# A transformer layer on eight cores: experts begun with high by high products, GpSimd for up's second half, and four of head 14's block transfers on GpSimd's queue

## The chip, the cores and the metric

The kernel runs on the 8 cores of one Trainium2 chip. Each core works alone on its share (half the queries of one of four sequences). The metric is the device time in microseconds (us) of the slowest core.

## The reference, cut to what matters

```python
xn = layernorm(x)                                   # x: (4, 1024, 256), eps 1e-5
# attention: 16 heads of 128, causal
q, k, v = (heads(xn @ W) for W in (Wq, Wk, Wv))
probs = softmax(mask(q @ k.T * 128 ** -0.5))
attn = (probs @ v) @ Wo
# feed-forward
h = square(relu(xn @ up_w)); shared = h @ down_w    # 256 -> 1024 -> 256
scale = sum(top_2(xn @ gate_w))                     # over 8 logits
y = shared + (xn @ expert_weight) * scale
out = x + attn + layernorm(y) * gamma + beta
```

All of it is float32.

## The kernel before, in words

**Precision.** TensorE multiplies operands of the type fp32r. Each float32 operand is kept as two of them, high (the rounded value) and low (what is left), and a product is three matmuls: high by low, low by high, high by high (the helper `three`, L575 to L579). ScalarE (ACT) makes the high part with a copy (helper `hi`, L752, so all of these show as L753), and VectorE (DVE) or GpSimd (POOL) subtracts to make the low part (on POOL the helper `low`, so L504).

**Order of the work.** One list, `STEPS`, is written out by hand: `PROLOGUE` (L68), `PERIOD` (L93, repeated per head) and `EPILOGUE` (L105). Every engine walks through the same list and does its own part of each step, in that order; nothing on an engine overtakes. A step is (kind, head or half, index, PSUM bank or engine). Steps that matter here:

- `norm`, `root`, `scale`: layernorm of the eight 128-row tiles. Tiles 0 to 3 are the core's own rows, tiles 4 to 7 the others. DVE takes statistics (L883), ACT computes a root by logarithm and exponential (L794, L796), DVE finishes it, and DVE (L917) or ACT (L800) scales a tile.
- `xturn i`: TensorE (PE) turns tile i (four transposes and two tiles for i = 4, 5), ACT makes the high part, DVE the low part (L931, semaphore `s_xtlo`).
- `split`: the high part (ACT) and the low part (DVE or POOL) of a weight: 4 is the expert and gate matrix (`eg`), 5 with index 0 to 3 a quarter of `up`, 6 is `down`, 0 to 3 are the parts of the attention weights of pair 0. After a split of an attention weight POOL also issues the load of the next pair's (L501).
- `expert i` (L644): six matmuls of 264 columns, x tile i by `eg`. They wait for the low part of x (`s_xtlo`) and of `eg` (`s_eglo`). A step `exhigh` is in the code (L637) but not in the list.
- `qk 0 i`, `own` (copies of x parts into another layout, POOL L536 or ACT), `up n i` (L659; 12 matmuls of 256 columns, then a relu on ACT, L821, then a square on DVE, L956), `hid` (high part of the square on ACT, low part on POOL, L540), `down`, `v 0 i`.
- `warm`, and `HOLD` ahead of the list: transposes of the identity matrix, with no use of their result, some after a wait on DVE's chain of small operations.

Limits written into the steps of up: the relu of square j waits for square j - 1 (L820), square j waits for the low part of square j - 2 (L955, `s_hlo`), the high part of `down` comes behind that of the last square on ACT, and `up 1 1` takes PSUM bank 6, which is free when the square of `up 1 0` has been taken (`s_sq`, 5).

**Transfers of blocks.** The probabilities of a head are turned in 32 by 32 blocks by DVE (`flip`, L999), and 16 DMAs of 80 KB carry the blocks between partition groups (`move`, L284). All 16 of heads 0 to 14 are issued by SyncE (SP, L470). Those of head 15 (48 KB) are shared: SP issues 8 (L473) and POOL 8, at the step `moves -1` (L552 to L555). When they have landed, `part n i` makes the high part (ACT) and the low part (POOL, or DVE at L1008 and L1006 for the last two heads), and `pv n i` multiplies with v. `wo n i` multiplies with the output weight, whose high part for the last pair is the step `weights -1 3`.

Of the kernel before, what the change touches and what calls it, by code (L numbers as in the profile page):

```python
# [21 lines left out]
KT = D // P  # L22
# [21 lines left out]
WARM_UP = 26  # L44
HOLD = ((2, 4), (3, 3), (5, 4), (6, 1), (7, 1), (8, 2), (9, 1), (10, 1))
POOL_LO = tuple(range(TAIL))
# [22 lines left out]
    ("norm", 0, 0, None), ("scale", 0, 0, "dve"), ("scale", 0, 1, "dve"), ("root", 0, 1, None), ("scale", 0, 2, "dve"),  # L69
    ("scale", 0, 3, "dve"), ("split", 4, 0, "dve"), ("warm", 0, 0, 1), ("warm", 0, 1, 0), ("xturn", 0, 0, 3), ("xturn", 0, 1, 6),  # L70
    ("xturn", 0, 2, 1), ("xturn", 0, 3, 4), ("warm", 0, 2, 0), ("warm", 0, 3, 5), ("expert", 0, 0, 3), ("split", 0, 0, "pool"),
    ("own", 0, 2, "pool"), ("own", 0, 0, "act"), ("split", 5, 0, "pool"), ("norm", 0, 1, None), ("expert", 0, 1, 4), ("expert", 0, 2, 3),
    ("scale", 0, 7, "dve"), ("scale", 0, 6, "dve"), ("split", 5, 1, "dve"), ("expert", 0, 3, 7), ("scale", 0, 4, "act"),
    ("scale", 0, 5, "act"), ("split", 2, 0, "pool"), ("qk", 0, 2, 6), ("qk", 0, 0, 5), ("own", 0, 3, "pool"), ("xturn", 0, 4, 4),
    ("xturn", 0, 5, 1), ("split", 5, 2, "dve"), ("split", 5, 3, "pool"), ("up", 0, 0, 3), ("up", 0, 1, 7), ("own", 0, 1, "pool"),
    ("hid", 0, 0, None), ("qk", 0, 1, 1), ("up", 0, 2, 5), ("hid", 0, 1, None), ("hid", 0, 2, None), ("up", 0, 3, 3), ("hid", 0, 3, None),
    ("split", 6, 0, "pool"), ("v", 0, 0, 4), ("up", 1, 0, 6), ("v", 0, 1, 7), ("exp", 0, 0, None), ("scores", 0, 0, None),
# [30 lines left out]
    ("flip", -1, 1, None), ("pv", -3, 1, None), ("scores", -1, 3, None), ("pv", -3, 2, None),  # L108
    ("exp", -1, 2, None), ("flip", -1, 2, None), ("pv", -3, 3, None), ("part", -3, 4, None), ("part", -3, 5, None),
    ("exp", -1, 3, None), ("flip", -1, 3, None), ("moves", -1, 0, None), ("v", -1, 2, 4), ("pv", -3, 4, None), ("wo", -4, 1, 0),  # L110
    ("pv", -3, 5, None), ("pv", -3, 6, None), ("out", -3, 0, None), ("part", -2, 0, None), ("part", -2, 1, None), ("v", -1, 3, 1),
    ("part", -2, 2, None), ("turn", -1, 0, 7), ("turn", -1, 1, 5), ("wo", -3, 0, 3), ("part", -2, 3, None), ("pv", -2, 0, None),
# [43 lines left out]
def begun(i):  # L156
    return any(step[:3] == ("exhigh", 0, i) for step in STEPS)
# [7 lines left out]
def layer_kernel(nc, x, x_own, w, up_w, down_w, eg_w, causal, gamma, beta, out):  # L165
    with ExitStack() as ctx:  # L166
# [3 lines left out]
        def sem(name):  # L170
            return ctx.enter_context(nc.semaphore(name))
# [78 lines left out]
        s_turned = sem("last_head_turned")  # L250
        s_last_by_sp, s_last_by_pool = sem("last_blocks_moved_by_sp"), sem("last_blocks_moved_by_pool")
        s_ptlo_pool = sem("pT_lo_made_by_pool")
# [38 lines left out]

        def wait_last_blocks(engine):

            engine.wait_ge(s_flip, 4 * (HEADS - 1) + 3)
            engine.wait_ge(s_pv, pv_count(HEADS - 3, TAIL))

# [58 lines left out]
        def wait_moved(engine, n):  # L355

            if n == HEADS - 1:
                engine.wait_ge(s_last_by_sp, 8 * GROUPS * GROUPS)
                engine.wait_ge(s_last_by_pool, 8 * GROUPS * GROUPS)
            else:  # L360
                engine.wait_ge(s_moved[n % 2], 16 * GROUPS * GROUPS * (n // 2 + 1))

# [28 lines left out]
        def pv_count(n, kt):  # L391
            return (TAIL + 1) * n + kt + 1
# [45 lines left out]
        def _(sp):  # L438
# [18 lines left out]
            for n in range(HEADS - 1):  # L457

                sp.wait_ge(s_flip, 4 * n + 4)
                if n == 0:  # L460
                    sp.wait_ge(s_ex, QT)
                    sp.wait_ge(s_up, 8)
                    sp.wait_ge(s_qk, 3)
                    wait_own(sp)
                elif n == 1:
                    sp.wait_ge(s_dn, QT)
                else:
                    sp.wait_ge(s_pv, pv_count(n - 2, TAIL))
                for m in range(GROUPS * GROUPS):
                    sp.dma_start(*move(n, m)).then_inc(s_moved[n % 2], 16)  # L470
            wait_last_blocks(sp)
            for m in range(0, GROUPS * GROUPS, 2):
                sp.dma_start(*move(HEADS - 1, m)).then_inc(s_last_by_sp, 16)  # L473
            for i in range(1, QT):
# [8 lines left out]
        def _(pool):  # L483
# [29 lines left out]

            pool.wait_ge(s_xn, sum(step[0] == "scale" and step[2] < QT and step[3] == "dve" for step in STEPS))
            for kind, n, i, where in STEPS:
# [49 lines left out]

        @block.tensor
        def _(pe):
# [25 lines left out]
            for kind, n, i, where in STEPS:  # L593
                if kind == "warm":
                    for _ in range(where):
                        pe.transpose(bank(0, 0, P), ident[:, :], ident[:, :])  # L596
# [47 lines left out]
                elif kind == "expert":  # L644
                    b = expert_bank(i, where)
                    if not begun(i):
                        take(b)
                    pe.wait_ge(s_xtlo, i + 1)
                    pe.wait_ge(s_eglo, 1)
                    for k in range(KT):  # L650
                        high, low = (t[:, k, i * P:(i + 1) * P] for t in (xq_hi, xq_lo))
                        if begun(i):
                            pe.matmul(bank(b, 0, GW), low, eg_hi[:, k, :], start=False, stop=False)
                            mm = pe.matmul(bank(b, 0, GW), high, eg_lo[:, k, :], start=False, stop=k == KT - 1)
                        else:
                            mm = three(bank(b, 0, GW), (high, low), (eg_hi[:, k, :], eg_lo[:, k, :]), k == 0, k == KT - 1)
                    mm.then_inc(s_ex, 1)
# [91 lines left out]
        def _(act):  # L749
# [5 lines left out]
            for kind, n, i, where in STEPS:  # L755
# [114 lines left out]
        def _(dve):  # L870
# [21 lines left out]
            for kind, n, i, where in STEPS:  # L892
# [199 lines left out]
```

## Time and profile before

| | us |
|---|---|
| median of 3 runs (lowest, highest) | 293.74 (293.05, 296.2) |
| the profiled execution | 293.44 |
| its slowest core, first to last instruction (core 2) | 291.6 |
| spans of the 8 cores | 290.3 to 291.6 |
| PE busy on core 2 | 285.2 (98%) |
| DVE, ACT, POOL busy | 219.8, 187.7, 172.4 |

The profiled execution's time stands 1.8 us above the span of its slowest core. PE, PEld, DVE, ACT, POOL and SP are the engines (PEld loads PE's weights); a name followed by q is an engine's sequencer. The granted TensorE clock is 0.997 to 1.000 of full speed on all cores.

### The profile page before, as it was taken

To read this page: it belongs to the slowest core of one execution; us is meant where nothing else is said; L and a number is where in the kernel's file an instruction comes from. 1 tells how busy PE (TensorE), PEld (TensorE's weight loads), DVE (VectorE), ACT (ScalarE), POOL (GpSimd) and SP (SyncE) were. 2 spreads that over 40 slices of the span, in tenths; PEclk is the share of its full clock that TensorE was granted. 3 is DMA by queue.
4 is the path that set the end of the run, shared out by engine and by line. 5 is a ranking of instruction groups with operands and counts; after the bars stand their busy time and mean duration, and the time that the engine had idled before them with its cause. 6 is when DMAs were issued, how large, how long until landed. Compare 5 with 4: busy or idle time off the path is not lost.

```text
span 291.6 us, 5476 instructions; the slowest of 8 cores (290.3 to 291.6 us)
## 1 busy us (share of the span) xinstructions
PE 285.2 (98%) x1805; PEld 259.4 (89%) x1805; DVE 219.8 (75%) x491; ACT 187.7 (64%) x392; POOL 172.4 (59%) x192
## 2 busy tenths in 40 slices
PE   7999999999999999999999999999999999999895
PEld 7989998898989898989898998989898989899894
DVE  4894663687789687868787787778776878587694
ACT  2687656547857575767657775858485847577562
POOL 1477829637577957195828683667548553647511
PEclk9999999999999999999999999999999999999999
DMA  6969223606463637263724454374625351515511
GB/s 191 233 168 133 19 73 89 165 0 158 128 155 84 152 91 179 59 146 97 160 84 124 130 137 116 76 178 115 141 67 148 84 134 36 125 42 141 139 30 72
DMA packets 25468, 33.54 MB, mean 115 GB/s; under 512 B 4832, under 2 KB 21856, under 8 KB 25312
## 3 DMA queue, kind: packets, MB, share of 16 engines
q1 hardware_dynamic: 22944, 25.45, 34.2%
q0 software_dynamic: 2496, 7.74, 12.0%
q8 instruction: 15, 0.25, 0.4%
q14 instruction: 13, 0.11, 0.2%
HBM read 12.20 MB, written 0.52 MB: 44 GB/s over the span
## 4 chain that ended last, share of the span: by engine, by line
PE 90%; SPq 4%; DVE 1%; issue 1%; DMA 1%; ACT 1%; DVEq 0%; POOL 0%; POOLq 0%; ACTq 0%
PE ps L578 85%; SPq L470 4%; PE ps L587 2%; PE ps L727 2%; DMA xq_eg_or_moved<-blocks_or_down_raw 1%; PE ps L592 1%; PE ps L604 1%; DVE acc_y L1029 1%; ACT up_or_pT L753 0%; ACT prob_or_up_raw L840 0%; DVE up_or_pT L1008 0%; DVE blocks_or_down_raw L999 0%; DVE up_or_pT L1006 0%; PE ps L596 0%; DVEq L166 0%
## 5 line engine op out<-in xcount | busy, mean ns | idle before, releaser
L504 POOL TENSOR_TENSOR w_lo<-w_raw_or_others,w_hi 128x512 fp32r<-128x512 f32 x32 | 41.6, 1301 | 37.3 <-ACT w_hi L753 37.2
L504 POOL TENSOR_TENSOR up_or_pT<-xq_eg_or_moved,up_or_pT 128x512 fp32r<-128x512 f32 (+2 forms) x42 | 41.9, 1020 | 33.9 <-ACT up_or_pT L753 33.7
L840 ACT ACTIVATE prob_or_up_raw<-ps,neg_max 128x256 f32<-128x256 f32 (+1 forms) x64 | 50.5, 789 | 14.0 <-DVE neg_max L985 13.8
L985 DVE CUSTOM_DVE_ANT_0 ps<-ps,mask 128x256 f32<-128x256 f32 (+1 forms) x64 | 52.3, 836 | 6.2 <-PE ps L578 5.2
L504 POOL TENSOR_TENSOR up_or_pT<-down_or_moved,up_or_pT 128x512 fp32r<-128x512 f32 (+2 forms) x42 | 42.1, 1015 | 18.5 <-ACT up_or_pT L753 18.3
L753 ACT ACTIVATE qk_hi<-ps 128x512 fp32r<-128x512 f32 x48 | 28.3, 596 | 25.6 <-PE ps L578 24.3
L939 DVE TENSOR_TENSOR qk_lo<-ps,qk_hi 128x512 fp32r<-128x512 f32 x32 | 22.1, 690 | 26.1 <-ACT qk_hi L753 26.0
L578 PE MATMUL ps<-w_lo,xT_hi 128*128 128x256 f32 x128 | 37.4, 292 | 0.0
L578 PE MATMUL ps<-xT_hi,w_hi 128*128 128x512 f32 x92 | 36.4, 395 | 0.0
L578 PE MATMUL ps<-w_hi,xT_lo 128*128 128x256 f32 x128 | 36.3, 284 | 0.0
L578 PE MATMUL ps<-xT_hi,w_lo 128*128 128x512 f32 x92 | 36.2, 394 | 0.0
L578 PE MATMUL ps<-xT_lo,w_hi 128*128 128x512 f32 x92 | 36.2, 394 | 0.0
L578 PE MATMUL ps<-w_hi,xT_hi 128*128 128x256 f32 x128 | 36.0, 281 | 0.0
L578 PE MATMUL ps<-qk_hi,qk_lo 128*128 128x512 f32 (+1 forms) x96 | 34.3, 358 | 0.0
L578 PE MATMUL ps<-qk_hi 128*128 128x512 f32 (+1 forms) x96 | 34.2, 357 | 0.0
L578 PE MATMUL ps<-qk_lo,qk_hi 128*128 128x512 f32 (+1 forms) x96 | 34.2, 356 | 0.0
L753 ACT ACTIVATE up_or_pT<-xq_eg_or_moved 128x512 fp32r<-128x512 f32 (+2 forms) x48 | 23.5, 521 | 14.6 <-PE ps L578 11.1
L999 DVE STREAM_TRANSPOSE blocks_or_down_raw<-prob_or_up_raw 128x512 f32<-128x512 f32 (+1 forms) x48 | 27.6, 604 | 6.8 <-ACT prob_or_up_raw L840 5.3
L578 PE MATMUL ps<-up_or_pT,v_or_hidden 128*128 128x256 f32 (+7 forms) x156 | 29.9, 318 | 1.4 <-DVE up_or_pT L1008 0.8
L753 ACT ACTIVATE up_or_pT<-down_or_moved 128x384 fp32r<-128x384 f32 (+2 forms) x46 | 22.4, 517 | 13.1 <-PE ps L578 11.7
L578 PE MATMUL ps<-up_or_pT,v 128*128 128x512 f32 (+5 forms) x144 | 29.7, 326 | 0.0
L999 DVE STREAM_TRANSPOSE blocks_or_relu<-prob_or_up_raw 128x512 f32<-128x512 f32 (+1 forms) x46 | 26.3, 599 | 4.4 <-ACT prob_or_up_raw L840 4.4
(122 smaller groups left out, 647.2 us busy)
## 6 DMA issues: line engine op xcount, KB each, us to landing
xq_eg_or_moved<-blocks_or_down_raw SPq DMA_DIRECT2D x128, 80.0 KB, 2.5
down_or_moved<-blocks_or_relu SPq DMA_DIRECT2D x112, 80.0 KB, 2.1
w_raw_or_others<-w POOLq DMA_DIRECT2D x28, 256.0 KB, 3.8
w_raw_or_others<-w SPq DMA_DIRECT2D x4, 256.0 KB, 7.4
prob_or_up_raw<-up_w SPq DMA_DIRECT2D x2, 512.0 KB, 8.8
blocks_or_down_raw<-down_w SPq DMA_DIRECT2D x1, 1024.0 KB, 5.4
acc_y<-x_own SPq DMA_DIRECT2D x2, 256.0 KB, 3.6
w_raw_or_others<-x SPq DMA_DIRECT2D x2, 256.0 KB, 6.2
```

The source lines that it names most:

```text
L470: sp.dma_start(*move(n, m)).then_inc(s_moved[n % 2], 16)
L504: return pool.tensor_tensor(dst, raw, high.bitcast(F32), ALU.subtract)
L578: mm = pe.matmul(dst, w_parts[a], m_parts[c], start=first and i == 0, stop=final and i == 2)
L587: pe.transpose(bank(0, 0, P), ident[:, :], ident[:, :])
L592: pe.transpose(bank(0, 0, P), ident[:, :], ident[:, :])
L604: mm = pe.transpose(bank(where, (k * len(tiles) + a) * P, P), xn_tile(t)[:, k * P:(k + 1) * P], ident[:, :])
L727: mm = pe.matmul(bank(pieces[-1][0], OWN - queries, queries), v[:, h], moved_of(n, i + a)[:, 0, GROUPS - queries // GROUP:, :], start=Fals ...
L753: return act.activation(dst, src, ACT.Copy, scale=scale)
L840: act.activation(prob_at(i), sc_cols(i), ACT.Exp, bias=neg_max[:, at:at + 1], scale=-1.0, accum_out=prob_sum[:, at:at + 1]).then_inc(s_exp, 1)
L939: ins = dve.tensor_tensor(qk_out(n, i, qk_lo), qk_in(n, i, where), h, ALU.subtract)
L985: dve.tensor_tensor_reduce(out=sc_cols(i), in0=sc_cols(i), in1=mask[:, S - 2 * P * (i + 1):S], scale=1.0, scalar=MASKED, op0=ALU.add, op1= ...
L999: ins = dve.transpose(blocks_of(n, gs, i), keys)
```

## The change

The expert steps are split: `exhigh i` does the two high by high matmuls of each tile, and `expert i` the other four, first low x by high `eg`, then high x by low `eg`. The low part of `eg` goes from DVE to POOL, and its high part on ACT moves behind those of x tiles 0 and 1. The low part of up's third quarter goes from DVE to POOL. On POOL, the attention weight split 2 and the copies `own 3` and `own 1` move behind up's splits. ACT's and DVE's parts of `qk 0 0` become a step of their own, `halves`, after `up 0 0`. The statistics of tiles 4 to 7 move ahead of the reading of expert 0. `HOLD` loses its last two entries and both `warm` steps with a count go; three `hold` steps with five transposes come in between. POOL issues transfers 12 to 15 of head 14 at a new step `moves -2`, SP the first 12. The step `weights -1 3` moves behind `part -1 1`. Some PSUM banks change.

```diff
+MOVES_BY_POOL = ((),) * (HEADS - 2) + (tuple(range(12, 16)), tuple(range(1, 16, 2)))
-HOLD = ((2, 4), (3, 3), (5, 4), (6, 1), (7, 1), (8, 2), (9, 1), (10, 1))
+HOLD = ((2, 4), (3, 3), (5, 4), (6, 1), (7, 1), (8, 2))
 PROLOGUE = [
...
-    ("scale", 0, 3, "dve"), ("split", 4, 0, "dve"), ("warm", 0, 0, 1), ("warm", 0, 1, 0), ("xturn", 0, 0, 3), ("xturn", 0, 1, 6),
-    ("xturn", 0, 2, 1), ("xturn", 0, 3, 4), ("warm", 0, 2, 0), ("warm", 0, 3, 5), ("expert", 0, 0, 3), ("split", 0, 0, "pool"),
-    ("own", 0, 2, "pool"), ("own", 0, 0, "act"), ("split", 5, 0, "pool"), ("norm", 0, 1, None), ("expert", 0, 1, 4), ("expert", 0, 2, 3),
-    ("scale", 0, 7, "dve"), ("scale", 0, 6, "dve"), ("split", 5, 1, "dve"), ("expert", 0, 3, 7), ("scale", 0, 4, "act"),
-    ("scale", 0, 5, "act"), ("split", 2, 0, "pool"), ("qk", 0, 2, 6), ("qk", 0, 0, 5), ("own", 0, 3, "pool"), ("xturn", 0, 4, 4),
-    ("xturn", 0, 5, 1), ("split", 5, 2, "dve"), ("split", 5, 3, "pool"), ("up", 0, 0, 3), ("up", 0, 1, 7), ("own", 0, 1, "pool"),
-    ("hid", 0, 0, None), ("qk", 0, 1, 1), ("up", 0, 2, 5), ("hid", 0, 1, None), ("hid", 0, 2, None), ("up", 0, 3, 3), ("hid", 0, 3, None),
+    ("scale", 0, 3, "dve"), ("xturn", 0, 0, 3), ("xturn", 0, 1, 6), ("hold", 9, 0, 1), ("hold", 10, 0, 2), ("split", 4, 0, "pool"),
+    ("xturn", 0, 2, 1), ("xturn", 0, 3, 4), ("hold", 10, 1, 2), ("exhigh", 0, 0, 5), ("exhigh", 0, 1, 7), ("exhigh", 0, 2, 0),
+    ("exhigh", 0, 3, 3), ("split", 0, 0, "pool"), ("own", 0, 2, "pool"),
+    ("own", 0, 0, "act"), ("split", 5, 0, "pool"), ("norm", 0, 1, None), ("expert", 0, 0, None), ("root", 0, 2, None), ("scale", 0, 7, "dve"),
+    ("scale", 0, 6, "dve"), ("expert", 0, 1, None), ("split", 5, 1, "dve"), ("expert", 0, 2, None), ("expert", 0, 3, None), ("scale", 0, 4, "act"),
+    ("scale", 0, 5, "act"), ("qk", 0, 2, 6), ("qk", 0, 0, 1), ("xturn", 0, 4, 4), ("xturn", 0, 5, 5),
+    ("split", 5, 2, "pool"), ("split", 5, 3, "pool"), ("up", 0, 0, 7), ("halves", 0, 0, 1), ("up", 0, 1, 0), ("own", 0, 3, "pool"),
+    ("own", 0, 1, "pool"), ("split", 2, 0, "pool"),
+    ("hid", 0, 0, None), ("qk", 0, 1, 4), ("up", 0, 2, 5), ("hid", 0, 1, None), ("hid", 0, 2, None), ("up", 0, 3, 3), ("hid", 0, 3, None),
...
 EPILOGUE = [
...
-    ("exp", -1, 2, None), ("flip", -1, 2, None), ("pv", -3, 3, None), ("part", -3, 4, None), ("part", -3, 5, None),
+    ("exp", -1, 2, None), ("flip", -1, 2, None), ("pv", -3, 3, None), ("part", -3, 4, None), ("part", -3, 5, None), ("moves", -2, 0, None),
...
-    ("part", -2, 4, None), ("pv", -2, 1, None), ("part", -2, 5, None), ("pv", -2, 2, None), ("wo", -3, 1, 2), ("weights", -1, 3, None),
-    ("part", -1, 0, 7), ("pv", -2, 3, None), ("pv", -2, 4, None), ("part", -1, 1, 5), ("pv", -2, 5, None), ("pv", -2, 6, None),
+    ("part", -2, 4, None), ("pv", -2, 1, None), ("part", -2, 5, None), ("pv", -2, 2, None), ("wo", -3, 1, 2),
+    ("part", -1, 0, 7), ("pv", -2, 3, None), ("pv", -2, 4, None), ("part", -1, 1, 5), ("weights", -1, 3, None), ("pv", -2, 5, None), ("pv", -2, 6, None),
...
                 for m in range(GROUPS * GROUPS):
-                    sp.dma_start(*move(n, m)).then_inc(s_moved[n % 2], 16)
+                    if m not in MOVES_BY_POOL[n]:
+                        sp.dma_start(*move(n, m)).then_inc(s_moved[n % 2], 16)
...
-            pool.wait_ge(s_xn, sum(step[0] == "scale" and step[2] < QT and step[3] == "dve" for step in STEPS))
             for kind, n, i, where in STEPS:
...
                 elif kind == "moves":
-                    wait_last_blocks(pool)
-                    for m in range(1, GROUPS * GROUPS, 2):
-                        pool.dma_start(*move(n, m)).then_inc(s_last_by_pool, 16)
+                    wait_late_blocks(pool, n)
+                    for m in MOVES_BY_POOL[n]:
+                        pool.dma_start(*move(n, m)).then_inc(s_by_pool[n % 2], 16)
...
                 elif kind == "expert":
...
+                    own = slice(i * P, (i + 1) * P)
                     pe.wait_ge(s_xtlo, i + 1)
+                    for k in range(KT):
+                        pe.matmul(bank(b, 0, GW), xq_lo[:, k, own], eg_hi[:, k, :], start=False, stop=False)
                     pe.wait_ge(s_eglo, 1)
                     for k in range(KT):
+                        mm = pe.matmul(bank(b, 0, GW), xq_hi[:, k, own], eg_lo[:, k, :], start=False, stop=k == KT - 1)
```

## Rows read from the trace of the kernel before

**Rows 1.** Waits of PE on core 2: total us, times, longest

```profile
PE ps L578 <- DVE up_or_pT L1008: 0.8, 1, 0.8
...
PE ps L578 <- DVE up_or_pT L1006: 0.6, 1, 0.6
```

**Rows 2.** Spans and granted clock of the cores

```profile
core 0: 291.3 us, clock 0.999
```

**Rows 3.** Timeline of PE and PEld, 6 to 21 us: start, us busy, operation

```profile
6.83 2.02 PE L592 MATMUL ps<-ident 128*128 128x128 f32 x17
...
8.80 1.09 PE L604 MATMUL ps<-ident,acc_y 128*128 128x128 f32 x8
...
10.45 3.40 PE L578 MATMUL ps<-xq_eg_or_moved 128*128 128x264 f32 x24
...
11.39 2.24 PEld L578 LDWEIGHTS ps<-xq_eg_or_moved 128*128 128x128 f32 x18 [0.19 <-DVE xq_eg_or_moved L931]
...
17.32 3.09 PE L578 MATMUL ps<-xq_eg_or_moved,up_or_pT 128*128 128x256 f32 x24
```

**Rows 4.** Timeline of ACT, 7 to 31 us

```profile
7.61 0.63 ACT L753 ACTIVATE xq_eg_or_moved<-v_tail_or_eg_raw 128x528 fp32r<-128x528 f32 x1
9.22 1.21 ACT L753 ACTIVATE xq_eg_or_moved<-ps 128x256 fp32r<-128x256 f32 x4 [0.98 <-PE ps L604]
...
17.85 1.08 ACT L753 ACTIVATE xT_hi<-ps 128x512 fp32r<-128x512 f32 x2
18.80 1.16 ACT L753 ACTIVATE up_or_pT<-prob_or_up_raw 128x512 fp32r<-128x512 f32 x2
...
27.77 1.90 ACT L753 ACTIVATE down_or_moved<-blocks_or_down_raw 128x2048 fp32r<-128x2048 f32 x1
...
30.04 0.59 ACT L821 ACTIVATE blocks_or_relu<-ps 128x512 f32<-128x512 f32 x1
```

**Rows 5.** Timeline of POOL, 17 to 25 us

```profile
17.07 1.48 POOL L504 TENSOR_TENSOR w_lo<-w_raw_or_others,w_hi 128x512 fp32r<-128x512 f32 x1 [1.74 <-ACT w_hi L753]
18.85 0.57 POOL L501 DMA_DIRECT2D w_raw_or_others<-w  x1 [0.31 <-POOL w_lo L504]
19.42 0.62 POOL L536 CAST xT_lo<-xq_eg_or_moved 128x512 fp32r<-128x512 f32 x1
20.05 1.29 POOL L504 TENSOR_TENSOR up_or_pT<-prob_or_up_raw,up_or_pT 128x512 fp32r<-128x512 f32 x1
...
23.23 1.29 POOL L504 TENSOR_TENSOR v_or_hidden<-blocks_or_relu,v_or_hidden 128x512 fp32r<-128x512 f32 x1 [0.88 <-ACT v_or_hidden L753]
```

**Rows 6.** Timeline of DVE, 20 to 32 us

```profile
20.11 1.78 DVE L921 TENSOR_TENSOR up_or_pT<-prob_or_up_raw,up_or_pT 128x512 fp32r<-128x512 f32 x1
...
30.79 0.68 DVE L956 SCALAR_TENSOR_TENSOR blocks_or_relu<-ps,blocks_or_relu 128x512 f32<-128x512 f32 x1
```

**Rows 7.** Timeline of PEld, 31 to 33 us: the weight loads of up 1 1

```profile
31.59 1.49 PEld L578 LDWEIGHTS ps<-xq_eg_or_moved,up_or_pT 128*128 128x128 f32 x12
```

**Rows 8.** The chain that ended last, 268 to 279 us: start, us, what

```profile
268.75 0.60 SPq L470
...
271.31 2.92 DMA xq_eg_or_moved<-blocks_or_down_raw
...
275.76 2.81 PE ps L578 x15
278.65 0.40 ACT w_hi L753
```

**Rows 9.** Timeline of POOL, 267 to 278 us

```profile
267.99 1.46 POOL L504 TENSOR_TENSOR up_or_pT<-down_or_moved,up_or_pT 128x256 fp32r<-128x256 f32 x2 [0.70 <-ACT up_or_pT L753]
272.86 4.28 POOL L555 DMA_DIRECT2D down_or_moved<-blocks_or_relu x8 [3.41 <-PE ps L727]
```

**Rows 10.** DMA issues by queue: KB each, median us from issue to landing

```profile
down_or_moved<-blocks_or_relu SPq DMA_DIRECT2D x8, 48.0 KB, 2.4
down_or_moved<-blocks_or_relu POOLq DMA_DIRECT2D x8, 48.0 KB, 2.1
```

More of the change, by code:

```diff
@@ L250, in layer_kernel @@
         s_turned = sem("last_head_turned")
-        s_last_by_sp, s_last_by_pool = sem("last_blocks_moved_by_sp"), sem("last_blocks_moved_by_pool")
+        s_last_by_sp = sem("last_blocks_moved_by_sp")
+        s_by_pool = [sem("blocks_moved0_by_pool"), sem("blocks_moved1_by_pool")]
         s_ptlo_pool = sem("pT_lo_made_by_pool")
@@ L290, in move, with wait_late_blocks @@
             return target[:, :, a, seen], source[:, :, b, seen]
-        def wait_last_blocks(engine):
-            engine.wait_ge(s_flip, 4 * (HEADS - 1) + 3)
-            engine.wait_ge(s_pv, pv_count(HEADS - 3, TAIL))
+        def wait_late_blocks(engine, n):
+            engine.wait_ge(s_flip, 4 * n + (3 if n == HEADS - 1 else 4))
+            engine.wait_ge(s_pv, pv_count(n - 2, TAIL))
         def qk_out(h, u, parts):
@@ L355, in wait_moved @@
         def wait_moved(engine, n):
+            by_pool = len(MOVES_BY_POOL[n])
             if n == HEADS - 1:
-                engine.wait_ge(s_last_by_sp, 8 * GROUPS * GROUPS)
-                engine.wait_ge(s_last_by_pool, 8 * GROUPS * GROUPS)
-            else:
-                engine.wait_ge(s_moved[n % 2], 16 * GROUPS * GROUPS * (n // 2 + 1))
+                engine.wait_ge(s_last_by_sp, 16 * (GROUPS * GROUPS - by_pool))
+            else:
+                engine.wait_ge(s_moved[n % 2], 16 * (GROUPS * GROUPS * (n // 2 + 1) - by_pool))
+            if by_pool:
+                engine.wait_ge(s_by_pool[n % 2], 16 * by_pool)
         def qk_count(n, i):
@@ L469, in _ @@
                 for m in range(GROUPS * GROUPS):
-                    sp.dma_start(*move(n, m)).then_inc(s_moved[n % 2], 16)
-            wait_last_blocks(sp)
-            for m in range(0, GROUPS * GROUPS, 2):
-                sp.dma_start(*move(HEADS - 1, m)).then_inc(s_last_by_sp, 16)
+                    if m not in MOVES_BY_POOL[n]:
+                        sp.dma_start(*move(n, m)).then_inc(s_moved[n % 2], 16)
+            wait_late_blocks(sp, HEADS - 1)
+            for m in range(GROUPS * GROUPS):
+                if m not in MOVES_BY_POOL[HEADS - 1]:
+                    sp.dma_start(*move(HEADS - 1, m)).then_inc(s_last_by_sp, 16)
             for i in range(1, QT):
@@ L594, in _ @@
                 if kind == "warm":
+                    for _ in range(where):
+                        pe.transpose(bank(0, 0, P), ident[:, :], ident[:, :])
+                elif kind == "hold":
+                    pe.wait_ge(s_dve, n)
                     for _ in range(where):
@@ L645, in _ @@
                     b = expert_bank(i, where)
-                    if not begun(i):
-                        take(b)
+                    own = slice(i * P, (i + 1) * P)
                     pe.wait_ge(s_xtlo, i + 1)
+                    for k in range(KT):
+                        pe.matmul(bank(b, 0, GW), xq_lo[:, k, own], eg_hi[:, k, :], start=False, stop=False)
                     pe.wait_ge(s_eglo, 1)
                     for k in range(KT):
[L651 to L656, printed above, removed]
+                        mm = pe.matmul(bank(b, 0, GW), xq_hi[:, k, own], eg_lo[:, k, :], start=False, stop=k == KT - 1)
                     mm.then_inc(s_ex, 1)
@@ L800, in _ @@
                     act.activation(xn_tile(i), x_tile(i), ACT.Identity, bias=offset[:, i:i + 1], scale=rstd[:, i:i + 1]).then_inc(s_xn_act, 1)
-                elif kind == "qk":
+                elif kind == "halves" or kind == "qk" and (n, i) != (0, 0):
                     act.wait_ge(s_qk, qk_count(n, i))
@@ L906, in _ @@
                 elif kind == "root":
-                    deviations_with_act(dve, link, 1)
+                    deviations_with_act(dve, link, i)
                 elif kind == "norm":
@@ L914, in _ @@
                     half_of_variance(dve, link, 2)
-                    deviations_with_act(dve, link, 2)
                 elif kind == "scale" and where == "dve":
@@ L932, in _ @@
                                       x_out(i, (xq_hi, xT_hi)).bitcast(F32), ALU.subtract).then_inc(s_xtlo, 1)
-                elif kind == "qk":
+                elif kind == "halves" or kind == "qk" and (n, i) != (0, 0):
                     dve.wait_ge(s_qkhi, qk_count(n, i))
```

## The prediction

> **What bounds the kernel now.** I read the page first (PE busy 98% of the span), then PE's waits: on core 2 two waits behind the first microseconds, 0.8 and 0.6 us [rows 1], both in the last 20 us. Between the first expert and 274 us the view shows no wait of PE at all. So nothing in the middle can be gained, and an edit pays only where PE does no useful work: ahead of the first expert, and at those two waits. The same view of the other seven cores lacks the 0.8 us; core 0 ends at 291.3 us without it [rows 2]. As the slowest core counts, that wait is worth 0.3 us at most.
>
> A dense PE can still have no slack. I looked for the releases that come last: the first weight load of `up 1 1` is at 31.59 us [rows 7], and the square that frees its bank runs from 30.79 and ends at 31.47 [rows 6]. Between DVE's ends and the loads of PE that wait for them lies about 0.1 us throughout, so here PE and the chain of squares arrive together. Whatever PE wins earlier is lost here unless this chain comes earlier too, and whatever delays the chain is added to the time in full, as all work behind is dense.
>
> **The start, on PE.** Before, 17 transposes of HOLD start at 6.83 and the 8 of `xturn` at 8.80 [rows 3], one per 0.109 us. Experts start at 10.45 and `qk 0 2` follows them at 13.57 (18 loads from 11.39 at a pitch of 0.121) [rows 3]. After: 15 transposes, so `xturn 0` is loaded at 8.36. ACT started 0.53 us after such a load (9.22 against 8.69), so the high parts of tiles 0 and 1 start at 8.9 and 9.2. Only then comes the high part of `eg`, which before started at 7.61 and took 0.63 [rows 4]: now 9.5 to 10.1. The high by high products need it and start at 10.2: 8 x 0.121 gives 11.2. POOL's low part of `eg` starts at 10.2 too. POOL takes 1.29 for 512 columns [rows 5], so 1.33 for 528: to 11.5. PE does expert 0's first two products, waits to 11.6, and does the other 14: 13.3. Gain on PE: 0.25 us (0 to 0.8, if `eg` were no wait at all). `qk 0 2` also needs POOL's low part of split 0, now behind `eg`: 11.5 + 1.3 = 12.8, in time. The statistics of tiles 4 to 7 end before ACT's root of them, which stays behind the load of up's first half (12.4), so the scales of these tiles end near 15.1 (DVE) and 15.6 (ACT), ahead of `xturn 4` at 16.0. `up 0 0` then starts 0.35 earlier, near 17.0 (17.32 before [rows 3]): 0.1 of it is a wait for a scale that goes.
>
> **The start, on POOL.** The low part of up's third quarter costs DVE 1.78 us at 20.11, and its end at 21.88 holds back square 0 and the third `up` [rows 6]. That goes. But look at what now stands on POOL ahead of the low part of square 0 (`hid 0 0`), which started at 23.23 after 0.88 us of idle time [rows 5]. ACT makes the high part of up's third quarter behind those of x tiles 4 to 7 in both orders: with `xturn 5` done its second one starts near 17.25, +0.54 by the pitch of the two in [rows 4], then 0.6: 18.4 (before, its two quarters ran from 18.80). From 18.5 POOL has, back to back:
>
> - up's quarters 3 and 4: 2 x 1.23 (start to start, 20.05 to 21.28) = 2.46
> - `own 3` and `own 1`: 2 x 0.62 [rows 5] = 1.24
> - the low part of split 2: 1.28, then 0.31 and the issue of its next load, 0.57 [rows 5] = 2.16
>
> That is 5.86, so `hid 0 0` starts at 24.3 and ends at 25.6, against 24.52 before: 1.1 us later. Its predecessors are not late: relu 0 follows up's high parts at 18.9, so square 0 is ready by 20.2 and its high part by 21.8. Before, split 2 and `own 3` (17.07 to 20.04 [rows 5]) filled POOL's wait for up's high parts; now POOL stands idle from about 15.6 to 18.5 and pays for them afterwards.
>
> From the end of `hid 0 0` to `up 1 1` the chain is serial, and the same in both kernels: square 2, its high part, relu 3, square 3, its high part, the high part of `down` (1.90 at 27.77), of `v 0 0`, relu 4 (30.04) [rows 4], square 4 (30.79) [rows 6]: 31.59 - 24.52 = 7.07. After: 25.6 + 7.07 = 32.7. PE would be there at 31.3, so it stands for 1.4 us, and goes on 1.1 us later than before. The low part of `down` on POOL, the flips and the exponentials behind are later by the same 1.1, so nothing is late twice. Bounds: without POOL's queue the chain is ready 1.1 earlier than before and PE keeps its 0.3 (-0.3); if ACT gets to up's high parts 0.3 later than I have it, +1.4. I take +1.1, since each duration has its row.
>
> The removed start wait of POOL (`s_xn`) costs and brings nothing: its first step waits for the high part of `eg`, which is later.
>
> **The end: four transfers.** Before, SP's twelfth issue starts at 268.75 and its sixteenth lands at 271.31 + 2.92 = 274.23; PE starts with `pv 14 0` 1.53 later, at 275.76 [rows 8], having been ready at 274.94. The other cores' last landing is at 272.0 to 273.2 and in time. After, POOL issues four behind its part of head 13, which ends at 269.45; its issues are 4.28 / 8 = 0.535 apart [rows 9] and land 2.1 after their start [rows 10]. The unknown is the lag of the first one: 0.31 behind a subtraction [rows 5], 0.94 in `moves` of head 15, where both waits ended at 271.92 and the first issue stands at 272.86 [rows 9]. With 0.31 the fourth starts at 271.4 and lands at 273.5: PE could start at 275.0, no loss. With 0.94 it lands at 274.1: every core stands 0.7 us. These bounds on the slowest core: -0.3 (core 2 falls to the level of core 0) and +0.4. I take 0.45, the nearer in kind being an instruction behind another: 273.65, a wait of 0.2 on each core, net -0.1.
>
> By the Trainium skill (DMA: Bandwidth & Descriptors, Latency and other measured facts) the first byte comes after about 1 us where GpSimd issues and after about 0.6 where SyncE does. That speaks against the move; by it the four would land 0.4 later, and the rival of late transfers below would hold. The trace shows the other sign: 2.1 us on POOL against 2.4 on SP for the same 48 KB [rows 10].
>
> **The end: the weight's high part.** ACT's 0.63 us at 278.65 holds back `part 15 0` until 279.19, which could start at about 279.0 [rows 8]. So the second wait shrinks by 0.15 to 0.2. In exchange POOL gets the high part at 280.6 and its low part ends at 281.9, when `wo 14 0` is due near 281.95: a wait of 0.1 may come back. Net -0.1 (-0.2 to +0.3).
>
> **Sum.** 293.44 (the profiled execution, 0.3 below the median shown) + 1.1 - 0.1 - 0.1 = 294.3 us. That is +0.3%, no change by a measurement of this kernel, which tells about 1%.
>
> **The rivals.**
>
> - *PE keeps its lead* (27%). If POOL reaches `hid 0 0` by 23.2, the chain is no later than before; at best PE keeps 0.3, and 0.3 and 0.1 come at the end: 292.7 us. For it: DVE's 1.78 us goes, squares 0 and 1 come 2 us earlier, and before POOL had 0.88 us of slack there. Against: the five steps above need 5.86 us in 4.7.
> - *The chain is late, but less* is inside the forecast (55%, own range 293.8 to 294.9).
> - *POOL's transfers hold every core* (12%). Place: `pv 14 0`; price 0.7 in place of a wait of 0.2, with the lag of 0.94, and it decides from a landing later than 273.4. With the 1.1 of the start: 294.9, and 295.4 if POOL's queue is 0.3 later too. Slower than before. For it: the only first issue of that kind lagged 0.94. Against: there POOL had been idle for 3.41 us [rows 9].
> - *The clock falls* (4%) in the new wait of 1.4 us behind a start with three fewer transposes: what takes 1 us at 2.4 GHz takes 2 at 1.2, so 3 us of work at the lower level add 3: 297 or later. Against: the clock stayed at its upper level, 0.999 and above, with waits of 0.8 and 0.6 us in the last 20 us [rows 1, 2].
> - 2% for what I don't see.
>
> Faster by over 1% (290.8) would need more than all idle time that I found: 3%. Slower by over 1% (296.7): 5%. Within: 92%. Range for 8 in 10: from the first rival's 292.5 to the third's 295.6.
>
> **What would show it.** A PE wait of about 1.4 us near 31 to 33 us, ended by DVE's square (L956); POOL's third low part of `up` starting near 18.5 and `hid 0 0` near 24.3; experts through at 13.3; at the end a wait at `pv 14 0` of 0 to 0.3 us and the one on L1006 at 0.4. Wrong if POOL starts `hid 0 0` before 23.5, or if PE has no wait near 32 us.

## The result and the profile after

The changed kernel takes 1.0044 of the time of the kernel before (95% interval 1.0028 to 1.0060). With the median of 24 runs of the kernel before, 293.54 us, this is 294.8 us: 1.3 us slower, and within what I called no change. Forecast were 294.3 us and a ratio of 1.003. In 10 of the 24 runs of the changed kernel, and in every run of e8 further down, some cores had a granted clock of about 0.90 or less, in the profiled one cores 2 and 3 (0.902), so the ratio is that of the other 14, and everything below is read from the six cores at full clock, for which core 6 stands.

Spans and granted clock of the cores, after:

```profile
core 0: 292.6 us, clock 1.000
...
core 5: 293.1 us, clock 1.000
core 6: 292.7 us, clock 1.000
```

Waits of PE on core 6, after (us in total, times, longest). L594 is the wait for the identity matrix in the first microseconds, which both kernels have:

```profile
PE ps L594 <- POOL ident L515: 1.5, 1, 1.5
PE ps L585 <- DVE blocks_or_relu L962: 1.4, 1, 1.4
PE ps L585 <- DVE up_or_pT L1012: 0.5, 1, 0.5
PE ps L653 <- ACT xq_eg_or_moved L760: 0.2, 1, 0.2
```

The wait of 1.4 us for the square (L962, before L956) is new; there was no such wait in [rows 1]. All six cores have it, at 1.4 to 1.5. The wait that core 2 alone had before `pv 14 0` (0.8 in [rows 1]) stands on none of the six, and the one at `part 15 0` went from 0.6 to 0.5.

Timeline of POOL on core 6, after (start, us busy, operation, in brackets the idle time before it); it answers to [rows 5]:

```profile
10.42 1.34 POOL L512 TENSOR_TENSOR xq_eg_or_moved<-v_tail_or_eg_raw,xq_eg_or_moved 128x528 fp32r<-128x528 f32 x1 [8.26 <-ACT xq_eg_or_moved L760]
...
18.73 2.55 POOL L512 TENSOR_TENSOR up_or_pT<-prob_or_up_raw,up_or_pT 128x512 fp32r<-128x512 f32 x2 [2.80 <-ACT up_or_pT L760]
21.22 0.62 POOL L543 CAST xT_lo<-xq_eg_or_moved 128x512 fp32r<-128x512 f32 x1
21.78 0.62 POOL L543 CAST xT_hi<-xq_eg_or_moved 128x512 fp32r<-128x512 f32 x1
22.35 1.29 POOL L512 TENSOR_TENSOR w_lo<-w_raw_or_others,w_hi 128x512 fp32r<-128x512 f32 x1
23.95 0.57 POOL L509 DMA_DIRECT2D w_raw_or_others<-w  x1 [0.31 <-POOL w_lo L512]
24.55 2.54 POOL L512 TENSOR_TENSOR v_or_hidden<-blocks_or_relu,v_or_hidden 128x512 fp32r<-128x512 f32 x2
```

Before its two subtractions for `up` POOL stands idle for 2.80 us. Then six operations follow without a gap but the 0.31 ahead of the load, and `hid 0 0` (24.55) comes last: 5.82 us after 18.73. On DVE and PE the same lateness shows, in order of time, square 0, the third square, then the weight load of `up 1 1`:

```profile
19.94 0.68 DVE L962 SCALAR_TENSOR_TENSOR blocks_or_relu<-ps,blocks_or_relu 128x512 f32<-128x512 f32 x1
...
25.95 0.69 DVE L962 SCALAR_TENSOR_TENSOR blocks_or_relu<-ps,blocks_or_relu 128x512 f32<-128x512 f32 x1 [2.77 <-POOL v_or_hidden L512]
```

```profile
32.85 1.25 PEld L585 LDWEIGHTS ps<-xq_eg_or_moved,up_or_pT 128*128 128x128 f32 x10 [1.58 <-DVE blocks_or_relu L962]
```

DVE stands idle for 2.77 us ahead of the third square, and what ends it is POOL's low part of square 0. `up 1 1` stands at 32.85, against 31.59 in [rows 7]. At the end, POOL on core 6, which answers to [rows 9]:

```profile
269.32 1.46 POOL L512 TENSOR_TENSOR up_or_pT<-down_or_moved,up_or_pT 128x256 fp32r<-128x256 f32 x2 [0.70 <-ACT up_or_pT L760]
270.73 2.17 POOL L562 DMA_DIRECT2D xq_eg_or_moved<-blocks_or_down_raw  x4
273.81 4.21 POOL L562 DMA_DIRECT2D down_or_moved<-blocks_or_relu  x8 [0.91 <-PE ps L734]
```

The first of the four issues has no idle time before it. ACT takes the blocks at 274.40, and no wait of PE comes of it:

```profile
274.40 1.15 ACT L760 ACTIVATE up_or_pT<-xq_eg_or_moved 128x512 fp32r<-128x512 f32 x2 [0.56 <-DMA xq_eg_or_moved<-blocks_or_down_raw]
```

### The profile page after: what moved, and what is told of

The parts are those of the page before. It is cut to its first block, busy times and chain, and to the rows that moved or that the text cites. A ratio compares the mean times of both kernels' runs of the same rounds, so it can differ in the third digit from the quotient of the medians.

```text
span 308.3 us, 5472 instructions; the slowest of 8 cores (291.9 to 308.3 us)
## 1 busy us (share of the span) xinstructions
PE 301.9 (98%) x1802; PEld 275.9 (89%) x1802; DVE 218.5 (71%) x489; ACT 189.8 (62%) x392; POOL 176.1 (57%) x198
## 4 chain that ended last, share of the span: by engine, by line
PE 92%; DMA 3%; DVE 1%; SPq 1%; ACT 1%; issue 1%; DVEq 0%; ACTq 0%
PE ps L585 89%; DMA prob_or_up_raw<-up_w 3%; PE ps L734 2%; DVE acc_y L1035 1%; PE ps L615 0%; SPq L451 0%; ACT up_or_pT L760 0%; PE ps L708 0%; SPq L446 0%; DVE up_or_pT L1012 0%; ACT w_raw_or_others L807 0%; DVEq L169 0%; SPq L448 0%; SPq L447 0%; DVE up_or_pT L1014 0%
## 5 line engine op out<-in xcount | busy, mean ns | idle before, releaser
L585 PE MATMUL ps<-w_lo,xT_hi 128*128 128x256 f32 x128 | 38.8, 303 | 0.0
L585 PE MATMUL ps<-xT_hi,w_hi 128*128 128x512 f32 x92 | 38.3, 416 | 0.0
L585 PE MATMUL ps<-xT_hi,w_lo 128*128 128x512 f32 x92 | 38.3, 416 | 0.0
L585 PE MATMUL ps<-xT_lo,w_hi 128*128 128x512 f32 x92 | 38.2, 416 | 0.0
L585 PE MATMUL ps<-w_hi,xT_lo 128*128 128x256 f32 x128 | 37.6, 293 | 0.0
L585 PE MATMUL ps<-w_hi,xT_hi 128*128 128x256 f32 x128 | 37.5, 293 | 0.0
L585 PE MATMUL ps<-qk_hi,qk_lo 128*128 128x512 f32 (+1 forms) x96 | 35.9, 374 | 0.0
L585 PE MATMUL ps<-qk_lo,qk_hi 128*128 128x512 f32 (+1 forms) x96 | 35.9, 374 | 0.0
L585 PE MATMUL ps<-qk_hi 128*128 128x512 f32 (+1 forms) x96 | 35.9, 374 | 0.0
L585 PE MATMUL ps<-up_or_pT,v 128*128 128x512 f32 (+5 forms) x144 | 31.5, 341 | 0.0
```

The costliest lines, as they stand in the source:

```text
L585: mm = pe.matmul(dst, w_parts[a], m_parts[c], start=first and i == 0, stop=final and i == 2)
```

## The experiments

Each ratio is to the kernel before, timed in turn with the experiment. Three questions: does the start alone cost the 1.3 us, is it POOL's order, and what does the end do by itself?

### The two halves by themselves (e1, e2)

e1 is the changed kernel with the `EPILOGUE` of before and no `moves -2`; e2 is the opposite, the kernel before with the changed end.

```diff
 e1, against the changed kernel
-MOVES_BY_POOL = ((),) * (HEADS - 2) + (tuple(range(12, 16)), tuple(range(1, 16, 2)))
+MOVES_BY_POOL = ((),) * (HEADS - 1) + (tuple(range(1, 16, 2)),)
```

> The change's start with the end of before. My theory (POOL's queue makes hid 0 0 late, the chain of squares hands that to PE): all of the loss is here, ratio to before 1.004 to 1.006, PE waits 1.4 to 1.6 us for a DVE square (L962) at 33 us, spans 1.2 to 1.5 us above those of before. Rival (the transfers on POOL or the moved weight cost it): ratio 1.000 to 1.001, because this kernel has neither.

Measured: 1.0055 (1.0037 to 1.0072), with the wait for the square at 1.4 to 1.5 us on six cores (0.6 and 0.5 on cores 4 and 5, whose granted clock was 0.989 and 0.990). The start alone gives the loss. Cores 0 and 6 also stood 0.6 and 0.8 us at `pv 14 0`, where SP's last transfer landed 2.62 and 2.86 us after its issue.

> The start of before with the change's end. My theory: 0.998 to 1.000 (no wait at pv 14 0 on any core, the wait on part 15 0 about 0.1 us shorter, given back at wo 14 0 by a wait of 0.1); PE without a wait at 32 us. Rival (the end costs it): 1.002 or more, with a longer PE wait behind 270 us.

Measured: 1.0039 (1.0024 to 1.0054). My theory missed. All eight cores stand 0.6 to 1.2 us at `pv 14 0`, a wait that the changed kernel, with the same end, does not have. Waits of PE on core 6 of e2 (L1014 is the part of head 14, L1012 that of head 15):

```profile
PE ps L584 <- DVE up_or_pT L1014: 1.2, 1, 1.2
PE ps L584 <- DVE up_or_pT L1012: 0.5, 1, 0.5
```

So the two halves do not add: +0.5% and +0.4% apart, +0.4% together.

### POOL's order (e3, e7, e4)

e3 takes two steps out of POOL's queue ahead of `hid 0 0`; e7 does the reverse to the kernel before, with nothing else of the change.

```diff
 e3, against the changed kernel
-    ("scale", 0, 5, "act"), ("qk", 0, 2, 6), ...
+    ("scale", 0, 5, "act"), ("split", 2, 0, "pool"), ("own", 0, 3, "pool"), ("qk", 0, 2, 6), ...
-    ... ("up", 0, 1, 0), ("own", 0, 3, "pool"), ("own", 0, 1, "pool"), ("split", 2, 0, "pool"),
+    ... ("up", 0, 1, 0), ("own", 0, 1, "pool"),
```

> The changed kernel with split 2 and own 3 back ahead of qk 0 2, where POOL idled for 3.8 us. My theory: hid 0 0 starts on POOL 2 us earlier or more (23.3 or before), the PE wait of 1.5 us at 33 us goes altogether, PE keeps the 0.3 us that it wins ahead of up 1 1: ratio 0.997 to 1.000. Rival (the chain of squares is late for ACT's or DVE's sake, as by the later high parts of up): the wait shrinks by less than 0.5 us, ratio 1.003 or more.

Measured: 1.0015 (1.0005 to 1.0026). The wait for the square is gone on all cores, and by the two ratios 0.9 of the 1.3 us with it. It gained less than expected, and the waits of PE on core 6 say why:

```profile
PE ps L585 <- DVE xT_lo L937: 0.6, 1, 0.6
PE ps L585 <- DVE up_or_pT L1012: 0.5, 1, 0.5
PE ps L653 <- ACT xq_eg_or_moved L760: 0.2, 1, 0.2
```

PE now waits for the low parts of x tiles 4 and 5, on five cores. They are late because DVE's subtraction for up's second quarter now runs beside POOL's for split 2. The same operation on DVE in e3 (core 6, POOL busy from 16.62) and in the changed kernel (core 6, POOL idle):

```profile
16.99 1.46 DVE L927 TENSOR_TENSOR up_or_pT<-prob_or_up_raw,up_or_pT 128x512 fp32r<-128x512 f32 x1
```

```profile
16.75 0.67 DVE L927 TENSOR_TENSOR up_or_pT<-prob_or_up_raw,up_or_pT 128x512 fp32r<-128x512 f32 x1
```

1.46 us against 0.67. The Trainium skill (GPSIMD Engine Reference, Key points) says that GpSimd shares its interfaces to SBUF with VectorE, and that instructions of VectorE with two inputs in SBUF suffer from it; the trace agrees for this one, which has two such inputs. On the three other cores (1, 5 and 7) DVE's subtraction started 0.05 to 0.3 us ahead of POOL's. There DVE's took its 0.67 us, POOL's 1.52 to 1.77 in place of 1.28, and PE does not wait for the low parts: who starts second pays. POOL's late order thus had a merit that I had not counted: it leaves DVE alone.

e7 is the kernel before with those two steps moved late:

```diff
-    ("scale", 0, 5, "act"), ("split", 2, 0, "pool"), ("qk", 0, 2, 6), ("qk", 0, 0, 5), ("own", 0, 3, "pool"), ...
+    ("scale", 0, 5, "act"), ("qk", 0, 2, 6), ("qk", 0, 0, 5), ...
-    ("up", 0, 1, 7), ("own", 0, 1, "pool"),
+    ("up", 0, 1, 7), ("own", 0, 3, "pool"), ("own", 0, 1, "pool"), ("split", 2, 0, "pool"),
```

> The kernel before with only split 2 and own 3 moved behind own 1, as the change has them. My theory (POOL's order ahead of hid 0 0 is the whole of the start's loss): up's fourth quarter starts at 19.9, then own 3, own 1, split 2 and its load are 4.2 us, hid 0 0 starts near 24.6 in place of 23.2, the squares are 1.4 us later, PE waits 1.2 to 1.5 us at up 1 1, ratio 1.004 to 1.006. Rival (only the third quarter on POOL makes the queue too long): below 1.001.

Measured: 1.0041 (1.0027 to 1.0054). A wait for the square of 1.2 to 1.3 us on all cores, as on core 0:

```profile
PE ps L578 <- DVE blocks_or_relu L956: 1.2, 1, 1.2
PE ps L578 <- DVE up_or_pT L1006: 0.6, 1, 0.6
```

The weight load of `up 1 1` starts at a median of 32.98 us over the cores, against 32.95 in the changed kernel and 31.55 before. The order of two steps is enough for the whole loss of the start. The steps move on every engine that has a part in them, so ACT's high part of split 2 moved too, but POOL has no idle time for it (core 0); the queue that is longer is POOL's. Experts in two passes, `eg` on POOL and the smaller `HOLD` aren't needed for it.

e4 gives up's third quarter back to DVE in the changed kernel (`("split", 5, 2, "dve")`).

> The changed kernel with the low part of up's third quarter back on DVE. My theory: POOL's queue ahead of hid 0 0 is shorter by that one subtraction, 1.23 us, and the PE wait at 33 us by as much: 0.2 to 0.5 us left, ratio 1.000 to 1.002. Rival (DVE is what makes the squares late, so its relief was worth having): square 0 comes later and the wait stays at 1.5 us or grows, ratio 1.004 or more.

Measured: 1.0049 (1.0032 to 1.0065), the wait for the square still 1.1 to 1.3 us on six cores (0.3 and 0.4 on cores 6 and 7, whose granted clock was 0.990 and 0.988). A miss. I had taken 1.23 us off POOL's queue and forgotten what starts it. POOL on core 0 of e4:

```profile
18.61 1.28 POOL L512 TENSOR_TENSOR up_or_pT<-prob_or_up_raw,up_or_pT 128x512 fp32r<-128x512 f32 x1 [3.47 <-ACT up_or_pT L760]
19.85 1.07 POOL L543 CAST xT_lo<-xq_eg_or_moved 128x512 fp32r<-128x512 f32 x1
20.86 0.61 POOL L543 CAST xT_hi<-xq_eg_or_moved 128x512 fp32r<-128x512 f32 x1
...
23.63 2.54 POOL L512 TENSOR_TENSOR v_or_hidden<-blocks_or_relu,v_or_hidden 128x512 fp32r<-128x512 f32 x2
```

The remaining subtraction waits for the fourth high part of `up`, which ACT makes some 0.5 us behind the third, and the copy beside DVE's subtraction takes 1.07 us in place of 0.62. From the 1.23 us taken off, 0.5 and 0.45 go, and 0.3 remains.

### Better orders (e8, e11)

Both put split 2 and `own 3` ahead still, behind up's second quarter in the list; e8 also moves `eg`'s high part on ACT ahead of those of x tiles 0 and 1.

```diff
 e11, against e3
-    ("split", 5, 1, "dve"), ("expert", 0, 2, None), ... ("scale", 0, 5, "act"), ("split", 2, 0, "pool"), ("own", 0, 3, "pool"), ...
+    ("split", 5, 1, "dve"), ("split", 2, 0, "pool"), ("own", 0, 3, "pool"), ("expert", 0, 2, None), ... ("scale", 0, 5, "act"), ...
```

> The changed kernel with split 2 and own 3 behind up's second quarter, and the high part of eg on ACT ahead of x tiles 0 and 1. My theory: no wait at 33 us, none on xT_lo (0.6 in e3), PE through its start 0.5 to 0.8 us earlier than before where the inputs are in time: ratio 0.996 to 0.999. Rival (the scales of tiles 4 to 7 bound the start, whatever stands in front): PE waits for them ahead of xturn 4 and the ratio is that of e3, 1.000 to 1.002.

e8 gave no ratio that can be compared. The trace of core 6, whose clock was full, shows no wait for the square, and new ones, for the scaling of the tiles:

```profile
PE ps L615 <- DVE acc_y L923: 1.1, 1, 1.1
PE ps L615 <- DVE w_raw_or_others L923: 0.7, 1, 0.7
```

Most of the first is not of the order: on this core its own part of x landed late, and DVE stood idle for it for 1.12 us; core 0, where that was 0.18, waits 0.2 in place of 1.1. The second is the scaling of tile 5 beside POOL, as in e11 below.

> The changed kernel with split 2 and own 3 directly behind up's second quarter in the list (e8 without the moved high part of eg). Theory: the wait of 1.4 us at DVE's square is gone, as in e3 and e8; the wait for the low part of x tiles 4 and 5 that e3 had (0.6 us) falls to 0.3 to 0.6, since the scales of these tiles come late, and the start gains little over the kernel before; ratio 1.000 to 1.002 (293.5 to 294.1 us). Rival (POOL's earlier split 2 holds up's first low parts and so up 0 0): a new wait of PE behind 17 us that ends with POOL's subtraction, ratio over 1.003.

Measured: 1.0032 (1.0019 to 1.0045), not below e3's, against my expectation; no wait for the square on any core. The new loss is at the transposes of tile 5. They start 0.11 to 0.13 us behind the end of DVE's last scaling on all eight cores, and stand 1.0 to 1.6 us behind those of tile 4, against 0.56 to 0.60 in e3 and the changed kernel. DVE scales two tiles, on core 0 of e11 (first) and of the changed kernel:

```profile
14.90 1.76 DVE L923 TENSOR_SCALAR w_raw_or_others<-w_raw_or_others,moments,rstd 128x256 f32<-128x256 f32 x2
```

```profile
15.52 0.72 DVE L923 TENSOR_SCALAR w_raw_or_others<-w_raw_or_others,moments,rstd 128x256 f32<-128x256 f32 x2
```

and POOL on core 0 of e11:

```profile
15.23 1.28 POOL L512 TENSOR_TENSOR w_lo<-w_raw_or_others,w_hi 128x512 fp32r<-128x512 f32 x1 [0.25 <-ACT w_hi L760]
```

So it is once more POOL beside DVE. In e3 a part of the scaling already falls beside POOL's subtraction for `up` (1.2 to 1.9 us for the two tiles), but is done before PE gets there. With split 2 directly behind, it takes 1.8 to 3.1 us, and PE waits. The rival had named POOL's work beside DVE and was right in kind; only its place was another. ACT, which makes the high part of split 2 ahead of its own two scalings here, starts these 0.16 us behind DVE's (0.12 in e3) and is done earlier than DVE (16.14 against 16.66 us, core 0), so PE does not wait for it at tile 5. How much of the step from 1.0015 to 1.0032 is this loss stays open: the intervals overlap, and on five cores of e11 `up`'s load also landed later than in e3, which moved DVE's scaling with it, as on some cores of the changed kernel. None of my orders beats the kernel before.

### The end, part by part (e5, e6, e9, e10)

e5 is e2 with `weights -1 3` in its old place, so the kernel before with the four transfers alone. e6 is the kernel before with only that step moved behind `part -1 1`.

> The kernel before with only the four transfers of head 14 on POOL. Theory I (the four transfers are behind the loss of e2: the 8 KB load of instructions crosses the last of them, one of its 16 packets starts only when that load ends, and it lands 2.6 us or more after its issue): ratio 1.003 to 1.005, a PE wait of 0.6 to 1.2 us at pv 14 0 on most cores. Theory II (the moved weight is behind it): 0.999 to 1.001 and no such wait beyond what the kernel before has on one core.

Measured: 1.0037 (1.0022 to 1.0051), 0.6 to 0.9 us at `pv 14 0` on all eight cores. The transfers are e2's loss.

> The kernel before with only the step weights -1 3 behind part -1 1. Both its effects are small by my working (the wait on part 15 0 shorter by 0.1, a wait of 0.1 at wo 14 0): 0.999 to 1.001. If the moved weight is behind the loss of e2: 1.003 or more.

Measured: 1.0007 (0.9998 to 1.0016); the wait at `part 15 0` went from 0.6 to 0.5. Nothing, as forecast.

Why do four transfers cost 0.6 us in e5 and nothing in the changed kernel? The fourth lands 2.68 us after its issue in e5 (271.42 to 274.10, core 0) and 1.96 in the changed kernel (272.36 to 274.32, core 6). What the DMA engines carried in 1.4 us from about that issue on, first e5 (core 0, 271.4 to 272.8), then the changed kernel (core 6, 272.3 to 273.7; the issue rows say KB each and median us to landing):

```profile
q0 software_dynamic: 84, 0.24, 67.6%
q14 instruction: 1, 0.01, 2.6%
...
xq_eg_or_moved<-blocks_or_down_raw POOLq DMA_DIRECT2D x2, 80.0 KB, 2.3
```

```profile
q0 software_dynamic: 84, 0.24, 65.7%
...
xq_eg_or_moved<-blocks_or_down_raw POOLq DMA_DIRECT2D x2, 80.0 KB, 2.0
```

In e5 an 8 KB packet of code falls in between. On all 16 cores of e2 and e5 one data packet of the fourth transfer starts within 0.01 us of that packet's end (in e5, core 0: code from 272.59 to 273.17, the data packet at 273.17, its neighbours at 272.77), so it waited for it, and the transfer lands 2.63 to 3.25 us after its issue. On the six cores of the changed kernel and on all of e3 and e10 the code packet starts 0.04 to 0.24 us behind the start of the last data packet, and the transfers land after 1.94 to 2.16. In the kernel before, core 2 had two code packets across the last of SP's transfers, the 2.92 in [rows 8]; the seven others took 2.07 to 2.09.

e9 tests that: e5 with 24 waits on POOL at its start that are satisfied already, so the same work with code in other places. e10 is the changed kernel with 4.

```diff
             link(pool.memset(mask[:, 0:S - 2 * P], 0.0))
+            for _ in range(24):
+                pool.wait_ge(s_pool, 1)
```

> The kernel before with the four transfers on POOL alone (as in e5), and 24 waits on POOL at its start, for a semaphore that its memset has raised already. They do no work; they only place all later instructions of POOL's stream 24 further along. Theory A (the 8 KB instruction packet that crosses the fourth transfer is a load of POOL's own stream: in the two kernels that collide it starts 1.13 to 1.19 us after POOL's fourth issue on most cores, in the changed kernel and e3 1.5 to 1.6, whatever the other engines do): the packet moves ahead of the fourth transfer, the fourth lands 1.95 to 2.16 us after its issue on all cores, and the wait at pv 14 0 (0.6 to 0.9 in e5) is at most 0.3; ratio to the kernel before 0.999 to 1.002 (e5: 1.0037). An earlier one of the four transfers may take the late landing in its place; it would then land at about the time of the fourth. Rival B (the packet belongs to another engine, or the late landing has to do with the transfer itself): the packet and the 2.6 to 3.0 us stay, wait 0.6 to 0.9, ratio 1.003 to 1.005.

Measured: 1.0019 (0.9999 to 1.0039). Waits of PE behind the start, core 0 of e5, then of e9, where all lines stand two further down, so that its L1014 is e5's L1012, the part of head 15:

```profile
PE ps L584 <- DVE up_or_pT L1014: 0.6, 1, 0.6
PE ps L584 <- DVE up_or_pT L1012: 0.6, 1, 0.6
```

```profile
PE ps L586 <- DVE up_or_pT L1014: 0.6, 1, 0.6
```

The wait at `pv 14 0` is gone on all eight cores, the code packet starts 1.44 to 1.68 us behind the fourth issue and behind the start of its last data packet, and the landing is at 1.95 to 2.21. With not one step of work changed, this shows that the place of the code made e5's wait; the two ratios (1.0037 and 1.0019) overlap in their intervals and say it less surely than the traces. But theory A said more, that the packet was POOL's own. Two code loads moved far ahead in e9 (from 84.4 to 71.5 and from 269.4 to 233.9 us, core 6), while the others came 1.0 to 1.7 us later; so these two are POOL's, and the packet that had crossed, which is neither, looks like another engine's.

What did e9 take away, then? Two things. The one is a lag: in e2 and e5 the first of the four issues has 0.18 to 0.20 us of idle time before it on every core, and the fourth stands 1.82 to 1.83 us behind the end of POOL's part (medians). In these two a load of POOL's code stands at 269.3 to 269.4 us (core 6), where the issues begin. In e9, where that load is gone, and in the changed kernel there is no lag, and the fourth issue stands at 1.58. The other is the crossing, worth some 0.7 us of landing, and the two hang together: the packet starts 1.13 to 1.28 us behind the fourth issue in e5, and of the 0.4 us by which this grows in e9, 0.25 is the issue that comes earlier. Behind the end of the part the packet moves only from 2.98 to 3.20 us (medians; 3.12 in the changed kernel). So e9 shows that POOL's code made the wait, and not how much of it came by the lag and how much by the packet's own place.

> The changed kernel with 4 such waits on POOL at its start. Theory A (instruction load of POOL's own stream): the packet, which in the changed kernel starts 1.5 to 1.6 us after POOL's fourth issue and so just behind its last data packet (1.3 us), comes earlier, near 1.0 to 1.3, and now crosses it: the fourth transfer lands 2.6 to 3.0 us after its issue, a wait of 0.6 to 0.9 comes up at pv 14 0, and the ratio to the kernel before rises from 1.0044 by 0.002 to 1.0065. Should four instructions bring it all the way ahead of the transfer, nothing changes. Rival B (the packet has another owner): distance 1.5 to 1.6, landing at 1.95 to 2.16, no wait at pv 14 0, ratio 1.003 to 1.006, as in the changed kernel. The wait of 1.4 us at the square stays in either case.

Measured: 1.0043 (1.0030 to 1.0056), no wait at `pv 14 0`, packet at 1.46 to 1.59 us: nothing changed, as rival B had it. Whose code the crossing packet is, and what moves it by the remaining 0.1 to 0.2 us, stays open.

## Why the prediction was right, and where it was not

**The time.** 294.3 forecast, 294.8 measured, by the mechanism named: POOL's queue ahead of `hid 0 0`. e7 (the order alone) and e3 (the order undone) show it from both sides.

**POOL's sum.** 5.86 us forecast, 5.82 measured; start 18.5 against 18.73; `hid 0 0` 24.3 against 24.55; `up 1 1` 32.7 against 32.85; PE's wait 1.4 against 1.4. Every term came from a row of the same operation.

**The start on PE.** This term was mis-sized. I gave `up 0 0` 0.35 us of gain. Over the cores it starts at a median of 17.29 both before (eight cores) and after (six): no gain. ACT ended `eg`'s high part 0.2 us later than I had it (10.27, core 6), the high by high products began at 10.41 and not at 10.2, and the 24 expert matmuls ran to 13.62 on core 6 (forecast 13.3). The error went on into the chain, since ACT gets to `up`'s third quarter only behind the tiles that `xturn 5` turns, which is POOL's 18.73 in place of 18.5. Net, `up 1 1` is later by 1.4 us (medians 31.55 and 32.95 over those cores), not by 1.1.

**The four transfers.** −0.1 forecast on the slowest core. The lag of the first issue was none (I took 0.45), the fourth landed 3.54 us behind the part's end (I had 4.2), and the wait of 0.2 did not come. In the changed kernel the sum is close by luck: the step left out what else the DMA engines carry, and in the kernel before (e5) this and the lag of 0.2 turn the same four issues into a wait of 0.6 to 0.9 us on every core. The 2.1 that I took for a landing was of 48 KB; the 80 KB took 1.95 to 2.03. From `up 1 1` to the end a core needs 259.57 us after and 259.43 before (medians), so the end gave nothing in the median, and 0.4 on the slowest core (260.0 on core 2 before, 259.6 on core 5 after).

**The weight's high part.** −0.1 forecast; e6 measured 1.0007 (0.9998 to 1.0016). The wait shrank by 0.1 in place of 0.15 to 0.2. At `wo 14 0`, where I feared 0.1, the view of waits shows none.

**The sums.** Some slip by little: the third rival's 294.9 and 0.3 more are 295.2 and not 295.4, the range's ends (292.5 and 295.6) lie 0.2 outside the rivals' 292.7 and 295.4, and 269.45 + 0.45 + 3 × 0.535 + 2.1 is 273.6. The forecast does not hang on them.

**The rivals.** *PE keeps its lead* fell with `hid 0 0` at 24.55. *POOL's transfers hold every core* did not happen in the changed kernel, and did in e2 and e5, at its place and near its price of 0.7, but not by its mechanism: the lag was 0.2, the landing late. *The clock falls*: the granted clock is 1.000 on six cores that all have the wait of 1.4 to 1.5 us.

## What to carry to other kernels

Sum up the whole queue of the engine that feeds a chain, from the release of its first member; work taken off it saves only what isn't waiting for the same release (e4). Before work is moved ahead on POOL, look at what DVE does in that time: a subtraction (e3) or a scaling (e11) that is on the way to PE loses there a part of what the queue gains. Where each core waits for its last DMA to land with no slack, a change in the length of an engine's code alone can bring or take a wait (0.6 to 0.9 us on every core here, by POOL's): before a small loss is put down to an edit, run the same edit with a few idle instructions ahead of it (e9).

## What the hardware showed that I had not expected

- One 8 KB packet of code across a transfer of 80 KB makes it land 2.63 to 3.25 us after its issue in place of 1.94 to 2.21, since one of its packets starts only behind the code.
- POOL issues an 80 KB transfer without a lag behind its own subtraction, and 0.2 us behind it where a load of its code stands there (e2, e5); behind 3.41 us of idle time it took 0.94 [rows 9].
- POOL's and DVE's subtractions of 512 columns take turns, as far as their times show. Where POOL's starts 0.1 to 0.4 us ahead (e3, five cores), POOL takes its usual 1.28 and DVE 1.44 to 1.72, ending some 0.55 us behind POOL. Where DVE's starts 0.05 to 0.3 ahead, DVE takes its usual 0.67 and POOL 1.52 to 1.77. In the kernel before, up's third quarter on DVE starts within 0.06 us of a subtraction on POOL: on six cores DVE takes 1.77 to 1.78 and POOL 1.28, on cores 4 and 5 DVE 0.69 and POOL 1.9. So the 1.78 that the prediction reads off core 2 is 0.69 of work and a wait for POOL.
- DVE's scaling of two tiles of 256 columns took 1.8 to 3.1 us beside POOL's subtractions in e11, and 0.72 without them (changed kernel, core 0). POOL's copy beside DVE's subtraction took 1.07 in place of 0.62 (e4).
